# Subtracting the softmax maxima on TensorE in four column tiles

### Which function is being tuned?

```python
content = jnp.einsum('bhqd,bhkd->bhqk', q, k)
relative = jnp.einsum('bhqd,qkd->bhqk', q, rpk)
scores = (content + relative) / jnp.sqrt(jnp.float32(hd))
w = jax.nn.softmax(scores, axis=-1)
out = jnp.einsum('bhqk,bhkd->bhqd', w, v) + jnp.einsum('bhqk,qkd->bhqd', w, rpv)
```

### Which lines change?

The 8 matmuls of a step with 128 output rows, weights 128 x 128 and 128 streamed columns, become 32 with 32 output rows, weights 128 x 32 and the same 128 streamed columns. Four consecutive ones write four different row groups of the bank, and each of them another group of columns, so that after four turns every row group has had all four.

```diff
                 pe.wait_ge(mcol_ready, n + 1)
                 for kh in range(KH):
-                    for g in range(G):
-                        ins = nc.tensor.matmul(ps_s[:, k % 2, kh, P * g:P * g + P],
-                                               mcol[:, k % 2, g:g + 1].to_broadcast([P, P]), negid[:, :],
-                                               start=False, stop=(g == G - 1), skip_group_check=True)
+                    for turn in range(G):
+                        for tile in range(4):
+                            g = (turn + tile) % G
+                            ins = nc.tensor.matmul(ps_s[32 * tile:32 * tile + 32, k % 2, kh, P * g:P * g + P],
+                                                   mcol[:, k % 2, g:g + 1].to_broadcast([P, 32]), negid[:, :],
+                                                   start=False, stop=(turn == G - 1), skip_group_check=True)
                     ins.then_inc((shifted0, shifted)[kh], 1)
```

### Where does the old version spend its time?

The page is one execution under the profiler, slowest core; times in us unless marked ns, Lnnn a source line. Parts: engine busy times, 40 slices in busy tenths (PEclk is TensorE's granted clock), DMA queues, the critical chain, the costliest instruction groups (busy, mean ns, idle before and its releaser), DMA issues.

```text
span 422.0 us, 23115 instructions
## 1 busy us (share of the span) xinstructions
PE 392.5 (93%) x9950; PEld 326.2 (77%) x9950; DVE 340.3 (81%) x708; ACT 278.8 (66%) x525; POOL 316.5 (75%) x386
## 2 busy tenths in 40 slices
PE   1799998879999999999999999999999999999985
PEld 1366565768888888888888788888888888888865
DVE  5888969756777788887888788888888888888785
ACT  3698896445776777676776667767767667766620
POOL 8768877447677777888787888788888888787560
PEclk9999999997999999999999999999999999999999
DMA  6556724833213452525333634463445535352696
GB/s 141 154 148 170 227 57 132 246 85 84 56 22 73 99 111 42 101 66 110 75 66 74 115 70 59 103 92 82 69 93 81 94 76 95 65 116 49 129 228 180
DMA packets 140399, 43.59 MB, mean 103 GB/s; under 512 B 102626, under 2 KB 135946, under 8 KB 140170
## 3 DMA queue, kind: packets, MB, share of 16 engines
q1 hardware_dynamic: 137010, 39.50, 43.8%
q10 hardware_dynamic: 3288, 2.62, 1.9%
HBM read 22.68 MB, written 16.30 MB: 92 GB/s over the span
## 4 chain that ended last, share of the span: by engine, by line
PE 68%; DVE 8%; SPq 8%; ACT 5%; DMA 5%; issue 4%; POOL 2%; ACTq 0%; DVEq 0%
PE ps_s L1150 12%; PE ps_s L1145 12%; PE ps_s L1282 12%; PE ps_o L1174 7%; PE ps_r L1210 6%; PE ps_o L1178 6%; PE ps_t L1157 4%; PE ps_r L1205 3%; SPq L260 3%; PE ps_t L1160 3%; SPq L270 2%; DMA qr_dram<-big 2%; ACT big L540 2%; DMA qbd<-q_dram 1%; ACT big L518 1%
## 5 line engine op out<-in xcount | busy, mean ns | idle before, releaser
L1009 POOL TENSOR_TENSOR big<-room,big 128x512 f16<-128x512 f32 x128 | 148.4, 1160 | 66.8 <-ACT big L1349 63.6
L1375 DVE TRANSPOSE_TENSOR_REDUCE tops<-ps_s 128x16 bf16<-128x512 f32 x256 | 168.5, 696 | 24.2 <-PE ps_s L1150 19.9
L1337 ACT ACTIVATE room<-ps_s 128x512 f32<-128x512 f32 x128 | 76.5, 598 | 104.8 <-PE ps_s L1282 102.2
L1150 PE MATMUL ps_s<-by_q_room,e 96*128 96x64 f16 x2048 | 103.8, 193 | 0.0
L1145 PE MATMUL ps_s<-qbd,kst 96*128 96x128 f16 x1024 | 100.2, 220 | 3.8 <-POOL by_q_room L352 1.7
L352 POOL COPY by_q_room<-qrel 96x256 uint32<-96x256 uint32 x128 | 81.1, 651 | 11.1 <-DMA qrel<-qr_dram 11.1
L1150 PEld LDWEIGHTS ps_s<-by_q_room,e 96*128 96x128 f16 x2048 | 86.0, 98 | 0.1
L1349 ACT ACTIVATE big<-room 128x512 f16<-128x512 f32 x128 | 80.5, 629 | 3.3 <-DMA y_dram<-big 3.3
L1282 PE MATMUL ps_s<-negid,mcol 128*128 128x128 bf16 x1024 | 79.1, 220 | 0.8 <-DVE mcol L1416 0.8
L1337 ACT ACTIVATE big<-ps_s 128x512 f32<-128x512 f32 x128 | 75.9, 593 | 2.3 <-PE ps_r L1210 2.3
L1145 PEld LDWEIGHTS ps_s<-qbd,kst 96*128 96x128 f16 x1024 | 61.7, 98 | 4.8 <-issue 2.8
(11 more groups left out here) (143 smaller groups left out, 534.9 us busy)
## 6 DMA issues: line engine op xcount, KB each, us to landing
rel_dram<-xr SPq DMA_DIRECT2D x30, 256.0 KB, 3.2
xr<-rel_dram SPq DMA_DIRECT2D x60, 128.0 KB, 3.7
kst<-big SPq DMA_DIRECT2D x48, 64.0 KB, 2.0
qrel<-qr_dram SPq DMA_DIRECT2D x192, 16.0 KB
qbd<-q_dram SPq DMA_DIRECT2D x192, 16.0 KB
y_dram<-big SPq DMA_DIRECT2D x4, 512.0 KB, 4.0
gv<-relv_dram SPq DMA_DIRECT2D x8, 256.0 KB, 3.0
big<-y_dram SPq DMA_DIRECT2D x4, 512.0 KB, 6.6
```

Of the source, the lines that this page charges most:

```text
L1009: nc.gpsimd.tensor_tensor(probs0[:, k // 8, 1, k % 8, :], p32[:, k % 2, :], probs0[:, k // 8, 0, k % 8, :], ALU.subtract).then_inc(lo0_rea ...
L1150: ins = nc.tensor.matmul(bank.rearrange("p (h q j) -> p h q j", q=Q0, j=J)[:, :, q, :], e4[:, first:first + P], rhs.rearrange("p (h j) -> ...
L1337: return nc.scalar.activation(dst.rearrange("p (g q h) -> p g q h", g=G, h=HH), ps_s[:, k % 2, kh, :].rearrange("p (g h q) -> p g q h", g= ...
L1375: ins = nc.vector.tensor_reduce(tops[:, k % 2, kh, :], ps_s[:, k % 2, kh, :].rearrange("p (j c) -> p j c", c=32), X_AXIS, ALU.max, apply_t ...
```

### How long did it take before?

| | |
|---|---|
| median of 2 runs | 420.29 us (419.56 to 421.02) |
| profiled execution, its own time | 423.88 us |
| span of its trace | 422.0 us |
| granted TensorE clock, mean | 0.991 |
| TensorE matmul busy | 392.5 us (93%), 9950 matmuls |
| TensorE weight loads busy | 326.2 us (77%), 9950 loads |
| VectorE busy | 340.3 us (81%) |
| GpSimd busy | 316.5 us (75%) |
| ScalarE busy | 278.8 us (66%) |
| subtraction matmuls (line 1282) | x1024, 79.1 us busy together |

### What was predicted before the run?

The prediction took TensorE as the bound in each of the loop's 128 steps. It summed 0.00 to 0.04 us a step, likeliest 0.03, times 128 to 3.8 us: 420.3 + 3.8 = 424 us, range 416 to 433.

### Did it help?

Change in run time: +15.3%.

The kernel with column tiles takes 483.7 us (median of 11 runs, 481.87 to 490.56) where the kernel before takes 419.78 us in the same comparison (median of 10, 418.45 to 421.54). The ratio is 1.1532, 95% interval 1.1496 to 1.1568: 15% slower. It is formed over the fast runs alone, without the one of 490.56 us, so it differs a little from the quotient of the medians. The prediction said 424 us.

The account below looks back on a forecast made before the run.

Parts of the forecast that it names:

- TensorE sets the end in the loop, what it costs there is paid whole: Main loop, 128 steps: TensorE waits at most 2.5 us in sum for another engine, so its changes reach the end nearly whole.
- The streamed work is the same, and 32 small matmuls take 0.03 us more than the 0.45 us of 8 large ones: Subtraction in each step: equal streamed work, 32 matmuls at 0.015 us take 0.48 us against 0.45 us, 0.03 us more.
- The pause at the switch from 128 to 32 output rows only moves: Around each step's subtraction: the 0.09 us pause moves from behind it to ahead of it, same length, saving nothing.
- The rival in which the pause vanishes, 412 us: Ahead of the subtraction: weights load under the 64-column matmuls, saving 0.09 us x 128 = 11.5 us; faster by over 2%: 0.05.
- that 48 more instructions a step could starve TensorE: TensorE's sequencer in each step: at 0.1 us a step, 433 us or more; slower by over 2%: 0.25.
- Signals to ScalarE a little later, absorbed: Signals to ScalarE in each step: up to 0.06 us later in 2.5 us, taken up by ScalarE's slack.

### Why was the prediction wrong?

The kernel with 32 column-tile matmuls took 483.7 us against 419.8 us before, ratio 1.1532 (1.1496 to 1.1568), where 424 us (416 to 433) had been forecast. The main cause: 24 more matmuls a step are 48 more instructions for TensorE, 197 in place of 149, and TensorE's instruction stream can't be refilled that fast. Refills come in blocks of 256 instructions (packets of 16,384 bytes); in the changed kernel they start 3.98 us apart in the mean, while at the old pace, a step in 2.53 us (324 us of loop over 128), TensorE would use one up in 2.53 x 256 / 197 = 3.3 us. So TensorE stops for about a microsecond after a whole number of blocks, 75 times, 62 us in all, and the loop is 61 us longer. Of the 88 gaps over 0.25 us in the loop 80 stand where a new block begins, and each ends 1.20 to 1.69 us after a packet of instructions has landed. With the same column tiles but 8 matmuls of 512 columns a step, hence 149 instructions, the kernel took 417.6 us, one stop without a releaser was left, and no gap stood at a block; with 16 more matmuls a step and no new column tile it took 463.8 us, with 52 gaps at a block. That isolates the number of instructions as the cause, and clears the tile form.

Point by point:

- **TensorE sets the end in the loop, what it costs there is paid whole: right.** The longest sum of its waits for another engine was 2.5 us before, and the 61 us more in the loop are the whole difference of the two traced spans, 483.2 - 422.0 us (the medians of all runs differ by 64 us).
- **The streamed work is the same, and 32 small matmuls take 0.03 us more than the 0.45 us of 8 large ones: right in kind, a little high.** From the first subtraction matmul to the next group's first the 32 take 0.46 us, 0.014 us each, where 0.015 had been read from the attention-value matmuls: 0.01 us more.
- **The pause at the switch from 128 to 32 output rows only moves: right.** Up to the subtraction 0.33 us in place of 0.24 us, behind it none. Both parts together are 0.79 us against 0.78 us, and the undisturbed step has 2.48 us in both kernels. By TensorE's execution alone the time would have stayed near 420 us.
- **The rival in which the pause vanishes, 412 us: did not happen.** The pause is there, 0.09 us long. With 8 matmuls of 512 columns the gain was 0.6% (ratio 0.9938, 0.9916 to 0.9959), of which 0.01 us a step, 1.3 us in all, shows in the two steps compared; where the rest comes from was not looked into.
- **The step that failed: that 48 more instructions a step could starve TensorE was named as a risk, priced at 0.1 us a step and left out of the sum.** It cost 61 / 128 = 0.48 us a step. The price rested on no row. One was to be had: the trace of the kernel before has 79 blocks in the instruction queue, in the loop 4.3 us apart in the median and never under 3.48 us. That kernel uses 149 instructions in 2.53 us, a block in 4.35 us, so this distance shows first how fast blocks were needed; but the change asked for one in about 3.3 us, shorter than the shortest distance that the trace had. The same trace shows that blocks come one after another: a packet lasts 1.08 us in the median, and none starts less than 2.38 us after the end of the one before it. That is an estimate of 3.5 us at best.
- **Signals to ScalarE a little later, absorbed: right as far as the trace tells.** ScalarE's idle time before its exponentials grew from 102.2 to 157.9 us, so it waits for TensorE more than before; TensorE's own waits for ScalarE from 60 to 470 us are 0.2 us.

The trace of the changed kernel parts the 3.9 us in three, all medians over the loop; which block a packet brings is read from the stops, each of which ends just after one has landed. A packet starts 1.3 us after TensorE has begun the block before the one that it brings, it lasts 1.05 us, and TensorE begins the new block 1.4 us after it has landed. So only one block is fetched ahead, and a stop follows where TensorE is through with a block in less than these 3.8 us. No run changed any of the three parts, and why the first and the last are so long stays open. Contention with the kernel's loads is not it: with the loads of queries cut to an eighth and those of the relative sums to one partition of 32, the share of the DMA engines fell from 0.34 to 0.15 and the blocks came no faster (89 instead of 91 in 360 us).

The Trainium skill, page "Runtime: NRT & Kernel Launch", section "Instruction fetch mechanics", says that instructions are refilled in blocks of 16 KiB, 256 instructions. The trace agrees: packets of 16,384 bytes, and 76 of 87 distances between gaps a multiple of 256. The same section calls the cost of crossing a block boundary "mostly hidden", because an engine dispatches slower than the blocks are filled. Here that holds up to 149 instructions in 2.53 us, and no longer at 165, with 16 column-tile matmuls, where the kernel is 3% slower (ratio 1.0293, 1.0157 to 1.0428); for TensorE in this kernel the measurement decides.

### What carries over to other kernels?

Cutting a matmul into more and smaller ones can leave TensorE's work equal and still cost 15%: count the instructions (two for a matmul) that TensorE needs per microsecond, and compare the time for 256 of them with the 3.9 to 4.1 us at which blocks came in the starved kernels here. The distance of the packets in a kernel that is not starved shows mostly its own need. At the pace of the kernel before, 4.35 us per 256 cost next to nothing (4 gaps at a block, 1.8 us), 3.9 us cost 3%, 3.6 us 9 to 10% and 3.3 us 15%. The mark in a profile is idle time with the releaser "issue" in the middle of groups of equal matmuls, at every line alike and at a fixed count of instructions; if column tiles are wanted, give each of them longer streams, not more of them. The kernel with 8 matmuls of 512 columns shows the price of that, not a way to do this subtraction: each of its row groups takes the maxima of one group of columns for all four.

### What did the runs show of the hardware that was not expected?

- TensorE got no more than about 256 instructions per 3.9 to 4.1 us, whatever it was to do: the mean distance in the loop is 4.07 us with 16 column-tile matmuls a step, 4.00 us with 24, 3.98 us with 32, 4.10 us with 16 more matmuls of 128 rows, and 4.07 us with 32 column-tile matmuls and smaller loads. The shortest single one is 3.28 us. In the loop of none of the seven traces does a packet start less than 2.30 us after the end of the one before it.
- Stops of about a microsecond, 75 in 400 us, left the granted clock as it was: 1.00 from 100 to 460 us in the changed kernel and from 100 to 400 us in the kernel before. The one fall to 1.2 GHz in the loop stands in both traces, 6.8 us long, from 93.5 and from 93.9 us, after TensorE had waited 1.8 us for GpSimd in each.
- Matmuls in four row groups side by side cost by columns: 32 of 128 columns take 0.46 us, 8 of 512 take 0.44 us, both with the next group following at once.
- With the loads of queries cut to an eighth in the changed kernel, TensorE waited 12.2 us for them from 85 to 460 us, where the changed kernel has no such wait and the kernel before has 1.1 us; the reason is open.
